# Two layer norms taken into the products behind them, and the feed-forward's bias product spread over the attentions

## Chip, cores and metric

One Trainium2 chip, all 8 cores; each core works on one of eight samples with weights of its own copy, and the cores don't talk to each other. The metric is the device time of the slowest core in microseconds.

## What is computed

Four layers follow each other on a sample `x` of 128 positions by 256 channels: a non-local block, an instance-normed attention, a transformer block (layer 2), and a recurrent block with a channel mix. The change lies in layer 2:

```
ln(x) = (x - mean) * rsqrt(var + 1e-5) * scale + bias          # over the 256 channels
h  = ln(x; ln1);  q, k, v = split(h @ w_qkv + b_qkv)
x  = x + attention(q, k, v, mask) @ w_ao + b_ao                 # 16 heads of 16
h  = ln(x; ln2);  q = h @ w_q + b_q;  k, v = split(enc @ w_kv + b_kv)
x  = x + attention(q, k, v, mask2) @ w_co + b_co
h  = ln(x; ln3)
x  = x + gelu(h @ w1 + b1) @ w2 + b2                            # 256 -> 1024 -> 256
attention: softmax(scores / sqrt(16) * mask - 10000 * (1 - mask)) @ v
```

## The kernel before

Each engine has a program of its own, in an order written out by hand, and the programs meet at semaphores. All tiles are f32 of 128 partitions; a 128x256 activation lies with the positions on the partitions, or turned, as two 128x128 halves with the channels on the partitions. `PS` is PSUM, eight banks of 512 columns. All loads are issued at the start from one queue (SyncE), in the order in which they are needed: masks, bias rows, `WO`, then `W1`, `W2` and the weights of layer 3.

A norm (`ln`, `turn_ln`, `ln_done`, `ln_turned`) goes around the engines: VectorE takes statistics (L772, L774), ScalarE the square root (L524), VectorE the reciprocal and the normalized rows `XH` (L777), TensorE turns them with two transposes (L1215), then ScalarE and VectorE each take one turned half to `LNT` with scale and bias of the channel (L532, L781). While that goes on, TensorE runs fillers, products that nobody reads (`keep_warm`, L1021). The query products follow (L1228), or the first products of the feed-forward (L1332).

In `attention`, TensorE makes four sets of scores, four heads each (L1258). VectorE masks them (L796); the fill of masked places is added by VectorE for the first and last set (L802), by GpSimd for the two between (L411). VectorE takes the maxima (L808), ScalarE the exponentials with their sums (L549). TensorE turns the probabilities a quarter at a time (L1299), VectorE copies each quarter from PSUM (`copied`, L826), and TensorE multiplies by the values (`context`, L1276). The residual, with the output bias already in it, is put into the bank of the output projection (`AO_BANK`) by a product with the identity ahead of the third quarter (L1292), and the projection adds to it (L1313). The second residual `X3B` and the third, `X4B`, are made by VectorE during the norm. The feed-forward keeps its result turned: sixteen products to four banks (L1332), GELU with the bias column from PSUM (L569), eight products with `W2` (L1338) into a bank that already holds `X4B` (L1326).

Of the kernel before, what the change touches and what calls it, by code (L numbers as in the profile page):

```python
# [16 lines left out]
P = 128  # L17
NB = 8
C = 128
# [32 lines left out]
AO_BANK = 3  # L52
CX_BANK, RBT_BANK = (0, 2), (4, 5)
# [7 lines left out]
LATE = 10  # L61
FIRST_ACT = dict(mt=1, th=2, at=3)

# [25 lines left out]
def four_layers(nc, first, cols, rows, kv_mask, bits, enc, masks, wh, wo, w_ff1, w_ff2, w3, maa_w1, maa_w2, td_w1, td_w2,  # L89
                sel, gather, out):  # L90
    with ExitStack() as stack:
# [44 lines left out]
        def rv(name):  # L136
# [11 lines left out]
        cell_act = sb("cell_act", [P, 8])  # L148
        X0S = sb("X0S", [P, N])
# [27 lines left out]
        SD = sb("SD", [P, 2, 128])  # L177
        XM = sb("XM", [P, N])
# [20 lines left out]
        XH = sb("XH", [P, 5, N])  # L199
# [5 lines left out]
        V2 = sb("V2", [P, 2, H2, 2 * D2])  # L205
        SM, PT2 = (AREA[:, i * 2 * H2 * C:(i + 1) * 2 * H2 * C].rearrange("p (a h c) -> p a h c", a=2, h=H2) for i in range(2))
# [39 lines left out]
        wh_in, wh_cross_in, rows_b_in, wo_in, masks_in, late_in, out_stored = (  # L246
            sem(s) for s in ("wh_in", "wh_cross_in", "rows_b_in", "wo_in", "masks_in", "late_in", "out_stored"))
        vq_in, mrow_in, mf_ready = sem("vq_in"), sem("mrow_in"), sem("mf_ready")
# [3 lines left out]
        pg_mm, pg_ready, mt_mm, first_act, at_mm, th_mm, y_mm, x1_ready = (  # L252
            sem(s) for s in ("pg_mm", "pg_ready", "mt_mm", "first_act", "at_mm", "th_mm", "y_mm", "x1_ready"))
        mask_ready, k_mm, kp_ready, ks_mm, ks_act = (
            sem(s) for s in ("mask_ready", "k_mm", "kp_ready", "ks_mm", "ks_act"))
        v_mm, v_ready, vsq_ready, ve_ready = sem("v_mm"), sem("v_ready"), sem("vsq_ready"), sem("ve_ready")
        q_mm, qp_ready, qs_mm, qs_act = (
            sem(s) for s in ("q_mm", "qp_ready", "qs_mm", "qs_act"))
# [64 lines left out]
        def _(sp):  # L323
# [19 lines left out]
            sp.dma_start(MASKS[:, :, :], masks[:, 0:2, :]).then_inc(masks_in, 16)  # L343
            sp.dma_start(row[:, NROW_A:NROW], rows[NROW_A:NROW].partition_broadcast(P)).then_inc(rows_b_in, 16)
            sp.dma_start(WO[:, :, :, :], wo).then_inc(wo_in, 16)
            sp.dma_start(W1[:, :, :], w_ff1).then_inc(late_in, 16)
# [15 lines left out]
        def _(pool):  # L362
# [6 lines left out]
            g.memset(V2[:, :, :, :], 0.0).then_inc(cleared, 1)  # L369

# [6 lines left out]
            g.tensor_copy(IDENT_B[:, :], IDENT[:, :]).then_inc(ident_b_ready, 1)  # L377

# [35 lines left out]
            pool.wait_ge(rows_b_in, 16)  # L414
# [8 lines left out]
            last.then_inc(v2_ready, 1)  # L423
            pool.wait_ge(fill_ready, 1)
            fills(0)
            fills(1)
# [28 lines left out]
        def _(act):  # L455
# [10 lines left out]
            act.wait_ge(mt_mm, 1)  # L466
            s.activation(MT[:, :], PS[0:CI, 1, 0:CI], ACT.Copy, scale=1.0 / N).then_inc(first_act, 1)
            act.wait_ge(cols_in, 16)
            act.wait_ge(th_mm, 1)
            s.activation(TH[:, :], PS[0:CI, 2, 0:N], ACT.Identity, bias=cv("theta_b", 0, CI)).then_inc(first_act, 1)  # L470
            act.wait_ge(at_mm, 1)
# [47 lines left out]
            s.activation(VE[:, :], PS[:, 7, 0:N], ACT.Copy).then_inc(ve_ready, 1)  # L519

            def ln_scale(i):

                act.wait_ge(ln_var, i + 1)
                s.activation(VEP[:, i:i + 1], BMV[:, i, 1:2], ACT.Sqrt, bias=(eps if i < 4 else eps_of_double)[:, :]).then_inc(ln_std, 1)  # L524

            def ln_turned(i, names):

                ln_scale(i)
                if i == 3:
                    s.activation(cell_act[:, 7:8], eps[:, :], ACT.Exp)  # L530
                act.wait_ge(ln_tr, i + 1)
                s.activation(LNT[:, i, 0, :], PS[:, TURN_BANK[0], 0:C], ACT.Identity, scale=cv(names[0]), bias=cv(names[1])).then_inc(ln_act, 1)  # L532

            def attention(a):

                act.wait_ge(qe_mm, 2 * a + 2)
                for par in range(2):
                    s.activation(QT[:, a, 2 + par, :], PS[:, 5, 0:C], ACT.Identity, scale=cv("parity", par),  # L538
                                 bias=cv(("bq_self", "bq_cross")[a], 2 + par)).then_inc(qt_act, 1)
# [21 lines left out]
            ln_turned(0, ("ln1_s", "ln1_b"))  # L561
            attention(0)
            ln_turned(1, ("ln2_s", "ln2_b"))
            attention(1)
            ln_turned(2, ("ln3_s", "ln3_b"))
            s.activation(cell_act[:, 3:4], eps[:, :], ACT.Gelu_apprx_tanh)
            for o in range(FF // P):
                act.wait_ge(ff_mm, o // 2 + 1)
                s.activation(HF[:, o, :], PS[:, 4 + o // 2, (o % 2) * C:(o % 2 + 1) * C], ACT.Gelu_apprx_tanh,  # L569
                             bias=cv("b1", o)).then_inc(ff_act, 1)  # L570
# [60 lines left out]
        def _(dve):  # L631
# [6 lines left out]
            v.memset(eps_of_double[:, :], 4 * EPS)  # L638
            v.memset(eps[:, :], EPS).then_inc(const_ready, 1)
# [13 lines left out]
            dve.wait_ge(pg_mm, 1)  # L653
# [17 lines left out]
            dve.wait_ge(k_mm, 1)  # L671
# [8 lines left out]
            dve.wait_ge(y_mm, 1)  # L680
            v.scalar_tensor_tensor(out=X1[:, :], in0=PS[:, 5, 0:N], scalar=bn[:, 2:3], in1=X0S[:, :], op0=ALU.mult,
                                   op1=ALU.add).then_inc(x1_ready, 1)
            dve.wait_ge(v_mm, 1)
# [3 lines left out]
            dve.wait_ge(q_mm, 1)  # L687
# [36 lines left out]
            dve.wait_ge(masks_in, 16)  # L724
# [45 lines left out]
            def ln(i, x, names, meanwhile=None):  # L770
# [6 lines left out]
                v.tensor_scalar(XH[:, i, :], x, BMV[:, i, 0:1], RSD[:, i:i + 1], ALU.subtract, ALU.mult).then_inc(ln_hat, 1)  # L777
                if meanwhile:
                    meanwhile()
                dve.wait_ge(ln_tr, i + 1)  # L780
                v.tensor_scalar(LNT[:, i, 1, :], PS[:, TURN_BANK[1], 0:C], cv(names[0], 1), cv(names[1], 1), ALU.mult,  # L781
                                ALU.add).then_inc(ln_dve, 1)

            def attention(a):
                dve.wait_ge(qe_mm, 2 * a + 1)
                for par in range(2):
                    v.tensor_scalar(QT[:, a, par, :], PS[:, 4, 0:C], cv("parity", par), cv(("bq_self", "bq_cross")[a], par),
                                    ALU.mult, ALU.add).then_inc(qt_dve, 1)
# [5 lines left out]
                def masked(k):  # L794
                    dve.wait_ge(sc_mm, 4 * a + k + 1)
                    v.scalar_tensor_tensor(out=SM[:, a, 4 * k:4 * k + 4, :], in0=PS[:, 4 * (k % 2):4 * (k % 2) + G, 0:C], scalar=float(D2) ** -0.5,  # L796
# [37 lines left out]
                copied(0)  # L834

# [4 lines left out]
                copied(1)  # L840
                copied(2)
# [14 lines left out]
            ln(0, X2[:, :], ("ln1_s", "ln1_b"))  # L856
            attention(0)
            after_attention = PS[:, AO_BANK, 0:N]
            dve.wait_ge(rows_b_in, 16)
            ln(1, after_attention, ("ln2_s", "ln2_b"),  # L860
               lambda: v.tensor_tensor(X3B[:, :], after_attention, rv("b_co"), ALU.add).then_inc(res_ready, 1))
            attention(1)
            ln(2, after_attention, ("ln3_s", "ln3_b"),
               lambda: v.tensor_tensor(X4B[:, :], after_attention, rv("b2"), ALU.add).then_inc(res_ready, 1))
# [15 lines left out]
            dve.wait_ge(enc_in, 16)  # L880
            for i in range(2):
                v.tensor_copy(LNX[:, 3 + i, :, 0:1], ENC[:, :, 1 - i:2 - i])  # L882
# [119 lines left out]
        def _(pe):  # L1002
# [43 lines left out]
            last.then_inc(pg_mm, 1)  # L1046
            mm(PS[:, 4, 0:N], part_of("wk"), CTX, start=True, stop=True).then_inc(k_mm, 1)
# [4 lines left out]
            last.then_inc(mt_mm, 1)  # L1052
            keep_warm(4, 7)
            pe.wait_ge(kq_in, 16)
            mm(PS[0:CI, 2, 0:N], part_of("theta"), X0, start=True, stop=True).then_inc(th_mm, 1)
            pe.wait_ge(first_act, FIRST_ACT["mt"])
            mm(PS[0:CI, 1, CI:CI + 128], MT[:, :], part_of("ww")[0:CI], start=True, stop=True).then_inc(at_mm, 1)
# [3 lines left out]
            mm(PS[:, 5, 0:N], AT[:, :], TH[:, :], start=True, stop=True).then_inc(y_mm, 1)  # L1061
# [149 lines left out]
            def turn_ln(i):  # L1211
                keep_warm((20, 14, 14, 14, 14)[i], 5)
                pe.wait_ge(ln_hat, i + 1)
                for c in range(2):
                    last = tr(PS[:, TURN_BANK[c], 0:C], XH[:, i, c * 128:(c + 1) * 128], IDENT[:, :])  # L1215
# [7 lines left out]
            def attention(a):  # L1223
# [16 lines left out]
                if a == 0:  # L1240
                    of_keys(0)
# [325 lines left out]
```

## Time and profile before

| | |
|---|---|
| median of 3 runs | 121.55 us (121.34 to 121.66) |
| the profiled execution | 121.58 us, its slowest core's span 119.8 us |
| spans of the 8 cores | 118.2 to 119.8 us, granted TensorE clock 1.000 on each |
| busy share of the span | TensorE 88%, VectorE 63%, ScalarE 55%, GpSimd 23% |

The busy share of TensorE holds the fillers. A line such as L1021 is a line of the kernel, PE is TensorE, PEld its weight loads, DVE VectorE, ACT ScalarE and POOL GpSimd. Starts are in us from the first instruction of the core. An f32 product is two instructions in these views, a transpose one.

### The profile page before, as it was taken

How to read it: one execution, taken by the hardware profiler on the slowest of the kernel's cores; microseconds unless marked ns; L12 is line 12 of the kernel's file. 1: busy time of each engine (PE TensorE's matmuls, PEld its weight loads, DVE VectorE, ACT ScalarE, POOL GpSimd, SP SyncE). 2: the span in 40 equal slices, each digit the busy share in tenths (PEclk: the TensorE clock that was granted, in tenths of full speed). 3: DMA queues.
4: the chain of work that ended last, by engine and by line, in shares of the span. 5: the costliest groups of instructions: out<-in, count | busy, mean ns of one | idle time of the engine just before them, and what ended most of it. 6: DMA issues, size and time to landing. Idle time of an engine off the chain costs nothing.

```text
span 119.8 us, 2466 instructions; the slowest of 8 cores (118.2 to 119.8 us)
## 1 busy us (share of the span) xinstructions
PE 105.7 (88%) x937; PEld 74.1 (62%) x937; DVE 75.7 (63%) x204; ACT 66.0 (55%) x184; POOL 27.2 (23%) x53
## 2 busy tenths in 40 slices
PE   6949989999999797879888889899799999998790
PEld 4835635554367475545665557698587999576480
DVE  4038769987286667995669993400719599853832
ACT  2202287888865228997365987675735634131550
POOL 4001204324740502500006910000006329100000
PEclk9999999999999999999999999999999999999999
DMA  3455899999996100000000000000000000000001
GB/s 92 65 170 151 236 307 290 306 318 324 323 321 262 77 0 0 0 0 5 0 0 0 0 5 0 0 0 0 0 5 3 0 5 5 0 0 0 0 0 44
DMA packets 4094, 9.93 MB, mean 83 GB/s; under 512 B 1041, under 2 KB 2674, under 8 KB 3698
## 3 DMA queue, kind: packets, MB, share of 16 engines
q1 hardware_dynamic: 4072, 9.77, 26.7%
q8 instruction: 7, 0.11, 0.4%
q14 instruction: 5, 0.04, 0.1%
q10 hardware_dynamic: 10, 0.00, 0.0%
HBM read 9.64 MB, written 0.13 MB: 82 GB/s over the span
## 4 chain that ended last, share of the span: by engine, by line
PE 62%; DVE 16%; ACT 10%; DMA 5%; issue 3%; POOL 1%; SPq 0%; DVEq 0%; POOLq 0%; ACTq 0%
PE PS L1021 8%; DMA row<-in_rows_dram 5%; ACT AREA L549 4%; PE PS L1137 4%; PE PS L1151 4%; PE PS L1332 3%; PE PS L1379 3%; PE PS L1338 3%; DVE AREA L796 2%; PE PS L1009 2%; DVE NMX L808 2%; PE PS L1276 2%; PE PS L1313 2%; PE PS L1109 2%; DVE XH L777 2%
## 5 line engine op out<-in xcount | busy, mean ns | idle before, releaser
L1021 PE MATMUL PS<-FILLER 128*128 128x256 bf16 x233 | 34.1, 283 | 1.6 <-POOL FILLER L368 0.9
L1021 PEld LDWEIGHTS PS<-FILLER 128*128 128x128 bf16 x233 | 21.8, 101 | 8.7 <-issue 2.3
L549 ACT ACTIVATE AREA<-AREA,NMX 128x128 f32<-128x128 f32 x32 | 12.4, 389 | 1.8 <-DVE NMX L808 1.8
L695 DVE TENSOR_REDUCE NMX<-PS 128x2 f32<-128x512 f32 x16 | 10.3, 683 | 1.0 <-PE PS L1109 0.9
L502 ACT ACTIVATE AREA<-PS 128x512 f32<-128x512 f32 x16 | 9.0, 596 | 2.4 <-PE PS L1137 2.0
L411 POOL TENSOR_TENSOR AREA<-AREA,FILL 128x512 f32<-128x512 f32 x4 | 5.0, 1272 | 20.8 <-DVE AREA L796 20.8
L1299 PE MATMUL PS<-IDENT,AREA 128*128 128x128 f32 x32 | 5.2, 285 | 1.8 <-ACT AREA L549 1.8
L796 DVE SCALAR_TENSOR_TENSOR AREA<-PS,MASKS 128x512 f32<-128x512 f32 x8 | 5.5, 686 | 1.6 <-PE PS L1258 1.5
L436 POOL TENSOR_TENSOR WORK<-WORK,SX 128x256 f32<-128x256 f32 x2 | 1.4, 724 | 21.2 <-ACT WORK L584 21.2
L549 ACT ACTIVATION_READ_ACCUMULATOR AREA<-AREA,NMX 128x1 f32 x32 | 6.0, 189 | 0.0
L1299 PEld LDWEIGHTS PS<-IDENT,AREA 128*128 128x128 f32 x32 | 3.4, 141 | 4.0 <-ACT AREA L549 4.0
L808 DVE TENSOR_REDUCE NMX<-AREA 128x4 f32<-128x512 f32 x8 | 5.5, 684 | 0.5 <-POOL AREA L411 0.5
L1137 PE MATMUL PS<-QS,KS 64*128 64x256 bf16 x32 | 5.5, 272 | 0.2 <-ACT QS L496 0.2
L1109 PE MATMUL PS<-KS,QS 64*128 64x256 bf16 x32 | 5.0, 271 | 0.3 <-ACT QS L488 0.2
L532 ACT ACTIVATE LNX<-PS,col 128x128 f32<-128x128 f32 x5 | 2.3, 455 | 5.3 <-PE PS L1215 5.3
L1258 PE MATMUL PS<-KT,QT 32*128 32x128 f32 x64 | 4.0, 320 | 1.1 <-ACT QT L538 0.9
L882 DVE COPY LNX<-ENC 128x2 f32<-128x2 f32 x2 | 0.2, 167 | 7.4 <-PE PS L1338 7.4
L1151 PE MATMUL PS<-AREA,VV 128*32 128x256 f32 x64 | 4.9, 390 | 0.0
L920 DVE TENSOR_TENSOR_SCAN AREA<-WORK,PS 128x512 f32<-128x512 f32 (+1 forms) x5 | 4.8, 989 | 0.0
L1258 PEld LDWEIGHTS PS<-KT,QT 32*128 32x128 f32 x64 | 2.6, 182 | 2.7 <-issue 2.5
L476 ACT ACTIVATE KS<-PS,col 128x512 bf16<-128x512 f32 x3 | 2.0, 691 | 4.1 <-PE PS L1036 4.1
L1137 PEld LDWEIGHTS PS<-QS,KS 64*128 64x128 bf16 x32 | 1.8, 94 | 3.7 <-ACT AREA L502 1.8
(276 smaller groups left out, 230.4 us busy)
## 6 DMA issues: line engine op xcount, KB each, us to landing
W<-in_w_ff_dram SPq DMA_DIRECT2D x2, 1024.0 KB, 15.1
W<-in_w_dram SPq DMA_DIRECT2D x1, 2048.0 KB, 17.0
WH<-in_wh_dram SPq DMA_DIRECT2D x2, 768.0 KB, 13.0
SEL<-in_sel_dram SPq DMA_DIRECT2D x1, 704.0 KB, 17.4
row<-in_rows_dram SPq DMA_DIRECT2D x1, 640.0 KB, 15.9
WO<-in_wo_dram SPq DMA_DIRECT2D x1, 512.0 KB, 15.5
BITS<-in_bits_dram SPq DMA_DIRECT2D x2, 192.0 KB
fst<-in_first_dram SPq DMA_DIRECT2D x1, 256.0 KB, 2.9
```

The costliest lines, as they stand in the source:

```text
L411: g.tensor_tensor(SM[:, a, hs, :], SM[:, a, hs, :], FILL[:, a, :].unsqueeze(1).to_broadcast([P, 4, C]), ALU.add).then_inc(sc_filled, 1)
L502: s.activation(PT[:, h, :, :], pair(3 + h % 2), ACT.Exp, scale=float(D1) ** -0.5).then_inc(t_exp, 1)
L549: last = s.activation(SM[:, a, h, :], SM[:, a, h, :], ACT.Exp, bias=NMX2[:, a, h:h + 1], accum_out=RS2[:, a, n:n + 1])
L695: v.tensor_reduce(NMX[:, :, h], pair(h % 3), AX.X, ALU.max, negate=True).then_inc(s_max, 1)
L796: v.scalar_tensor_tensor(out=SM[:, a, 4 * k:4 * k + 4, :], in0=PS[:, 4 * (k % 2):4 * (k % 2) + G, 0:C], scalar=float(D2) ** -0.5, in1=MASK ...
L808: v.tensor_reduce(NMX2[:, a, 4 * k:4 * k + 4], SM[:, a, 4 * k:4 * k + 4, :], AX.X, ALU.max, negate=True).then_inc(sc_nmax, 1)
L1021: mm(pair(bank)[:, 0, :].rearrange("p (r n) -> p r n", r=2), FILLER[:, :], FILLER[:, :].unsqueeze(1).to_broadcast([P, 2, P]), start=True, ...
L1109: last = mm(PS[:, h % 3, q * N:(q + 1) * N], QS[r:r + ROWS1, m, q * 128:(q + 1) * 128], KS[r:r + ROWS1, m, :], start=True, stop=True)
L1137: last = mm(PS[:, 3 + h % 2, k * N:(k + 1) * N], KS[r:r + ROWS1, m, k * 128:(k + 1) * 128], QS[r:r + ROWS1, m, :], start=True, stop=True)
L1151: last = mm(PS[32 * i:32 * i + 32, 6 + j % 2, (j // 2) * N:(j // 2 + 1) * N], VV[:, k, VC * h:VC * h + 32], PT[:, h, k, :], start=(k == 0) ...
L1258: last = mm(PS[:, 4 * (t % 2) + g, 0:C], QT[32 * g:32 * g + 32, a, t, :], KT[32 * g:32 * g + 32, a, t // 2, :], start=True, stop=True)
L1299: last = tr(PS[:, bank, g * C:(g + 1) * C], SM[:, a, 4 * k + g, :], IDENT[:, :])
```

## The change

The norms `ln2` and `ln3` are no longer applied to rows. With `x` centred over the channels, `ln(x) @ w` is `((x_centred * scale) @ w) / std + bias @ w`:

- The output projection runs twice: as rows into `AO_BANK`, as before, for the statistics and the residual; and turned, from `WOC`, a centred copy of `WO`, with the centred residual `X2BC` or `X3BC`, into `XT_BANK`, so that the channels lie on the partitions and no transpose is needed. ScalarE scales one turned half, VectorE the other (`ln_folded`).
- `1/std` of `ln2` comes in as the scale of the masking of the scores (with the 1/4 of the heads folded in). What the biases give, `ln2_b @ w_q + b_q`, is made once (`LQ`), and added to the queries as a product with a diagonal of the standard deviations (`query_bias`).
- `1/std` of `ln3` is spread over the partitions by a product of ones with a diagonal, and VectorE multiplies each group of the feed-forward by it into `U`, which GELU then reads. The bias column `ln3_b @ w1 + b1` (`FB`) is made in three pieces (`ff_bias`): ahead of the self-attention, in the self-attention and in the cross-attention, in part in the place of fillers. The second and third piece go to `AO_BANK`.
- ScalarE takes the row sums of `WO` and of two bias rows by activations with a sum. GpSimd centres `WO` and the residuals, makes `X3B`, and the diagonal of `b_q`.
- The product that puts `X4B` into its bank goes from ahead of the `W1` products to behind them. The copies of two `ENC` columns go ahead of the wait for the feed-forward. The waits for masks, rows and `WO` become one (`mid_in`), `W1` gets one of its own, and eight semaphores of the first layers become one counter.

The diff, cut to its core (renamed waits and declarations left out):

```diff
-AO_BANK = 3
-CX_BANK, RBT_BANK = (0, 2), (4, 5)
+AO_BANK, XT_BANK = 3, (4, 6)
+CX_BANK, RBT_BANK = (0, 2), (5, 5)
+FB_OF = ((0, 1, 2), (3, 4, 5), (6, 7))
+FB_N = 64
...
# GpSimd
+            step(g.tensor_tensor(BQS[:, :], col[:, o:o + 4:2], col[:, o + 1:o + 4:2], ALU.add))
+            for e in range(2):
+                last = g.tensor_scalar(DBQ[:, e, :], IDENT[:, :], BQS[:, e:e + 1], None, ALU.mult)
...
+            def residual_centred(a, to, x):
+                g.tensor_scalar(to, x[:, :], BMV[:, a, 0:1], MB[:, a:a + 1], ALU.subtract, ALU.add).then_inc(centred_ready, 1)
+            def wo_centred(a):
+                pool.wait_ge(row_means, a + 2)
+                for c in range(2):
+                    last = g.tensor_scalar(WOC[:, a, c, :], WO[:, a, c, :], WOM[:, a, c:c + 1], None, ALU.add)
+                last.then_inc(centred_ready, 1)
+            pool.wait_ge(row_means, 1)
+            residual_centred(0, X2BC, X2B)
+            wo_centred(0)
             pool.wait_ge(fill_ready, 1)
             fills(0)
+            wo_centred(1)
+            pool.wait_ge(res_copied, 1)
+            g.tensor_tensor(X3B[:, :], XN[:, :], rv("b_co"), ALU.add).then_inc(res_ready, 1)
+            pool.wait_ge(res_ready, 1)
+            residual_centred(1, X3BC, X3B)
             fills(1)
# ScalarE
+            for i, name in enumerate(("b_ao", "b_co")):
+                last = s.activation(JUNK[:, i, :], rv(name), ACT.Copy, scale=-1.0 / N, accum_out=MB[:, i:i + 1])
...
+            def ln_folded(i, name):
+                act.wait_ge(ln_tr, LN_TR[i][0])
+                s.activation(LNT[:, i, 0, :], PS[:, XT_BANK[0], 0:C], ACT.Copy, scale=cv(name)).then_inc(ln_act, 1)
+                ln_scale(i)
+                if i == 1:
+                    s.activation(XN[:, :], PS[:, AO_BANK, 0:N], ACT.Copy).then_inc(res_copied, 1)
...
             ln_turned(0, ("ln1_s", "ln1_b"))
+            s.activation(LQ[:, :], PS[:, 1, 0:N], ACT.Copy, scale=float(D2) ** -0.5).then_inc(lq_ready, 1)
+            for a in range(2):
+                for c in range(2):
+                    last = s.activation(JUNK[:, 2 + 2 * a + c, :], WO[:, a, c, :], ACT.Copy, scale=-1.0 / N, accum_out=WOM[:, a, c:c + 1])
+                last.then_inc(row_means, 1)
             attention(0)
...
-                act.wait_ge(ff_mm, o // 2 + 1)
+                act.wait_ge(ff_scaled, o // 2 + 1)
+                act.wait_ge(fb_ready, 3)
+                s.activation(HF[:, o, :], U[:, o, :], ACT.Gelu_apprx_tanh, bias=FB[:, o:o + 1]).then_inc(ff_act, 1)
# VectorE
+            def ff_bias(n):
+                dve.wait_ge(folded_mm, FOLDED_MM["ff_bias"][n])
+                v.tensor_tensor(FB[:, os[0]:os[-1] + 1], PS[:, (0, AO_BANK, AO_BANK)[n], 0:len(os) * FB_N:FB_N], col[:, o:o + len(os)],
+                                ALU.add).then_inc(fb_ready, 1)
+            def ln_folded(i, x, name, scaled):
+                step(v.bn_stats(BST[:, i, :], x))
+                v.bn_aggr(BMV[:, i, :], BST[:, i, :]).then_inc(ln_var, 1)
+                dve.wait_ge(ln_tr, LN_TR[i][1])
+                v.tensor_scalar(LNT[:, i, 1, :], PS[:, XT_BANK[1], 0:C], cv(name, 1), None, ALU.mult).then_inc(ln_dve, 1)
+                dve.wait_ge(ln_std, i + 1)
...
+                    v.tensor_scalar(DIAG[:, i - 1, :], IDENT[:, :], VEP[:, i:i + 1], None, ALU.mult).then_inc(ln_hat, 1)
+                    step(v.reciprocal(RSD[:, i:i + 1], VEP[:, i:i + 1]))
...
+                                           scalar=RSD[:, 1:2] if a else float(D2) ** -0.5,
...
                 copied(0)
+                if a == 1:
+                    ff_bias(2)
...
                 copied(1)
+                if a == 0:
+                    ff_bias(1)
                 copied(2)
...
+            step(v.tensor_copy(RSDB[:, :], PS[:, 2, 0:C]))
+            for j in range(FF // N):
+                dve.wait_ge(ff_mm, j + 1)
+                v.tensor_tensor(U[:, 2 * j:2 * j + 2, :], half(4 + j, 0), RSDB[:, :].unsqueeze(1).to_broadcast([P, 2, C]),
+                                ALU.mult).then_inc(ff_scaled, 1)
+                if j == 0:
+                    v.tensor_tensor(X4B[:, :], after_attention, rv("b2"), ALU.add).then_inc(res_ready, 1)
# TensorE
+            def ff_bias(n, os, bank, done):
+                for o in os:
+                    for c in range(2):
+                        last = mm(PS[:, bank, i * FB_N:(i + 1) * FB_N], W1[:, c, o * P:(o + 1) * P],
+                                  cv("ln3_b", c).to_broadcast([P, FB_N]), start=(c == 0), stop=(c == 1))
             def turn_ln(i):
-                keep_warm((20, 14, 14, 14, 14)[i], 5)
+                if i == 0:
+                    for c in range(2):
+                        mm(PS[:, 1, 0:N], cv("ln2_b", c).to_broadcast([P, P]), weight(3, c), start=(c == 0), stop=False)
+                    for e in range(2):
+                        last = mm(PS[:, 1, e * P:(e + 1) * P], ONESF[:, :], DBQ[:, e, :], start=False, stop=(e == 1))
+                    pe.wait_ge(w1_in, 16)
+                    ff_bias(0, FB_OF[0], 0, True)
+                keep_warm((4, 14, 14, 14, 14)[i], 5)
...
+                def query_bias(e):
+                    mm(PS[:, 4 + e, 0:C], block_of(LQ, e), DIAG[:, 0, :], start=False, stop=True).then_inc(qe_mm, 1)
...
-                keep_warm((0, 8)[a], 3)
+                if a == 0:
+                    ff_bias(1, FB_OF[1][0:2], AO_BANK, False)
+                else:
+                    ff_bias(2, FB_OF[2], AO_BANK, True)
...
                     if k == 1:
-                        keep_warm(4, AO_BANK)
+                        if a == 0:
+                            ff_bias(1, FB_OF[1][2:], AO_BANK, True)
+                        else:
+                            keep_warm(2, 4)
+                        mm(PS[:, XT_BANK[0], 0:C], block_of((X2BC, X3BC)[a], 0), IDENT[:, :], start=True, stop=False)
                     if k == 2:
+                        pe.wait_ge(fb_ready, a + 2)
...
                 pe.wait_ge(rb_ready, a + 1)
+                pe.wait_ge(ct_ready, 2 * a + 1)
                 sums_turned(1)
+                mm(PS[:, XT_BANK[1], 0:C], block_of((X2BC, X3BC)[a], 1), IDENT[:, :], start=True, stop=False)
                 context(3).then_inc(cx_mm, 1)
...
+                after_context(0)
+                after_context_turned(0, 0)
+                pe.wait_ge(ct_ready, 2 * a + 2)
+                after_context(1).then_inc(ao_mm, 1)
+                after_context_turned(0, 1).then_inc(ln_tr, 1)
+                after_context_turned(1, 0)
+                last = after_context_turned(1, 1)
+                last.then_inc(ln_tr, 1)
...
-            turn_ln(1)
-            turn_ln(2)
...
             for o in range(FF // P):
+                if o == 2:
+                    pe.wait_ge(ln_hat, 3)
+                    mm(PS[:, 2, 0:C], ONESF[:, :], DIAG[:, 1, :], start=True, stop=True).then_inc(folded_mm, 1)
...
+            pe.wait_ge(res_ready, 2)
+            mm(PS[:, 0, 0:N], IDENT[:, :], X4B[:, :], start=True, stop=False)
```

## Rows read from the trace of the kernel before

**Rows 1.** Chain that ended last, 52 to 62: start us, us, engine, line

```profile
...
52.94 0.61 DVE AREA L826
...
55.74 1.20 PE PS L1313 x4
...
56.97 0.43 DVE BST L772
...
57.44 0.19 DVE BMV L774
...
59.81 1.13 PE PS L1228 x8
...
61.27 0.48 PE PS L1258 x8
...
```

**Rows 2.** The same chain, 69 to 84

```profile
...
69.33 0.66 PE PS L1299 x4
...
72.51 1.19 PE PS L1313 x4
...
76.67 3.69 PE PS L1332 x32
...
80.36 3.47 PE PS L1338 x16
...
83.86 0.24 DVE LNX L882 x2
...
```

**Rows 3.** Timeline, TensorE: start us, us, line, operation, count

```profile
...
37.80 2.35 PE L1021 MATMUL PS<-FILLER 128*128 128x256 bf16 x20
...
52.30 0.66 PE L1299 MATMUL PS<-IDENT,AREA 128*128 128x128 f32 x4 [0.45 <-ACT AREA L549]
...
```

**Rows 4.** Timeline, VectorE

```profile
...
40.19 0.61 DVE L777 TENSOR_SCALAR XH<-X,BMV,RSD 128x256 f32<-128x256 f32 x1
...
50.17 0.68 DVE L802 TENSOR_TENSOR AREA<-AREA,FILL 128x512 f32<-128x512 f32 x1
...
```

**Rows 5.** The page's 40 slices of the span: GB/s moved

```profile
...
GB/s 92 65 170 151 236 307 290 306 318 324 323 321 262 77 0 0 0 0 5 0 0 0 0 5 0 0 0 0 0 5 3 0 5 5 0 0 0 0 0 44
...
```

**Rows 6.** Timeline, ScalarE; in brackets idle time before

```profile
...
43.51 0.46 ACT L538 ACTIVATE QT<-PS,col 128x128 f32<-128x128 f32 x1 [1.72 <-PE PS L1228]
...
44.74 0.37 ACT L543 ACTIVATE KT<-PS,col 128x128 f32<-128x128 f32 x1 [0.77 <-PE PS L1235]
...
```

**Rows 7.** Groups by line, 37.5 to 56.9: busy us, mean ns

```profile
...
L549 ACT ACTIVATE AREA<-AREA,NMX 128x128 f32<-128x128 f32 x16 | 6.2, 387 | 0.5 <-DVE NMX L808 0.5
...
L549 ACT ACTIVATION_READ_ACCUMULATOR AREA<-AREA,NMX 128x1 f32 x16 | 3.0, 187 | 0.0
...
```

**Rows 8.** Timeline, GpSimd and VectorE, 89.5 to 104.5

```profile
...
90.38 0.43 DVE L895 TENSOR_TENSOR WORK<-WORK,LNX 128x256 f32<-128x256 f32 x1
...
92.34 0.72 POOL L436 TENSOR_TENSOR WORK<-WORK,SX 128x256 f32<-128x256 f32 x1
...
92.34 1.00 DVE L895 TENSOR_TENSOR WORK<-WORK,LNX 128x256 f32<-128x256 f32 x1
...
```

**Rows 9.** Timeline, GpSimd

```profile
...
32.35 1.24 POOL L402 TENSOR_SCALAR XN<-XM,MOM 128x256 f32<-128x256 f32 x1
...
39.78 0.88 POOL L422 TENSOR_TENSOR V<-VE,row 128x128 f32<-128x128 f32 x2
...
47.03 2.50 POOL L411 TENSOR_TENSOR AREA<-AREA,FILL 128x512 f32<-128x512 f32 x2 [6.37 <-DVE AREA L796]
...
66.47 0.69 POOL L430 TENSOR_SCALAR QS<-MW,col 128x160 f32<-128x160 f32 x1
...
```

**Rows 10.** Groups by line, VectorE, whole span

```profile
...
L781 DVE TENSOR_SCALAR LNX<-PS,col 128x128 f32<-128x128 f32 x5 | 2.1, 411 | 1.3 <-PE PS L1215 1.3
...
L664 DVE SCALAR_TENSOR_TENSOR KRES<-PS,col,KP 128x256 f32<-128x256 f32 x1 | 0.5, 484 | 0.0
...
```

**Rows 11.** Timeline, VectorE, 56 to 90

```profile
...
68.45 0.68 DVE L826 COPY AREA<-PS 128x512 f32<-128x512 f32 x1
...
```

More of the change, by code:

```diff
@@ L60 @@
 STACK_BANK = ((2, 3, 4, 5), (0, 1, 6, 7))
-LATE = 10
+LATE = 9
+FIRST_MM = {name: i + 1 for i, name in enumerate(("pg", "k", "mt", "th", "at", "y", "v", "q"))}
 FIRST_ACT = dict(mt=1, th=2, at=3)
+FOLDED_MM = dict(query_bias=1, ff_bias=(2, 3, 4), deviations=5)
+FB_OF = ((0, 1, 2), (3, 4, 5), (6, 7))
+FB_N = 64
+LN_TR = (1, (2, 3), (4, 5), 6, 7)
+CENTRED = dict(residual_self=1, wo_self=2, wo_cross=3, residual_cross=4)
 COLS = {}
@@ L148, in four_layers @@
         cell_act = sb("cell_act", [P, 8])
+        eps_16 = sb("eps_16", [P, 1])
+        ONESF = sb("ONESF", [P, P])
+        BQS = sb("BQS", [P, 2])
+        DBQ = sb("DBQ", [P, 2, P])
+        MB = sb("MB", [P, 2])
+        WOM = sb("WOM", [P, 2, 2])
+        RSDB = sb("RSDB", [P, C])
+        FB = sb("FB", [P, FF // P])
         X0S = sb("X0S", [P, N])
@@ L177, in four_layers @@
         SD = sb("SD", [P, 2, 128])
+        X2BC, X3BC, LQ = (x[:, :, :].rearrange("p q n -> p (q n)") for x in (MN, EX, SD))
+        DIAG = SQ
+        WOC = KS[:, :, :].rearrange("p m n -> p (m n)").bitcast(F32).rearrange("p (a c n) -> p a c n", a=2, c=2)
         XM = sb("XM", [P, N])
@@ L342, in _ @@
             sp.dma_start(WH[:, :, 0:3 * N], wh[:, :, 0:3 * N]).then_inc(wh_in, 16)
[L343 to L346, printed above, removed]
+            sp.dma_start(MASKS[:, :, :], masks[:, 0:2, :]).then_inc(mid_in, 16)
+            sp.dma_start(row[:, NROW_A:NROW], rows[NROW_A:NROW].partition_broadcast(P)).then_inc(mid_in, 16)
+            sp.dma_start(WO[:, :, :, :], wo).then_inc(mid_in, 16)
+            sp.dma_start(W1[:, :, :], w_ff1).then_inc(w1_in, 16)
             sp.dma_start(W2[:, :, :], w_ff2).then_inc(late_in, 16)
@@ L537, in attention @@
                 for par in range(2):
-                    s.activation(QT[:, a, 2 + par, :], PS[:, 5, 0:C], ACT.Identity, scale=cv("parity", par),
-                                 bias=cv(("bq_self", "bq_cross")[a], 2 + par)).then_inc(qt_act, 1)
+                    if a == 0:
+                        s.activation(QT[:, a, 2 + par, :], PS[:, 5, 0:C], ACT.Identity, scale=cv("parity", par),
+                                     bias=cv("bq_self", 2 + par)).then_inc(qt_act, 1)
+                    else:
+                        s.activation(QT[:, a, 2 + par, :], PS[:, 5, 0:C], ACT.Copy, scale=cv("parity", par)).then_inc(qt_act, 1)
                     if a == 0 and par == 0:
@@ L856, in _ @@
             ln(0, X2[:, :], ("ln1_s", "ln1_b"))
+            ff_bias(0)
             attention(0)
             after_attention = PS[:, AO_BANK, 0:N]
-            dve.wait_ge(rows_b_in, 16)
-            ln(1, after_attention, ("ln2_s", "ln2_b"),
-               lambda: v.tensor_tensor(X3B[:, :], after_attention, rv("b_co"), ALU.add).then_inc(res_ready, 1))
+            dve.wait_ge(mid_in, 48)
+            ln_folded(1, after_attention, "ln2_s", False)
             attention(1)
-            ln(2, after_attention, ("ln3_s", "ln3_b"),
-               lambda: v.tensor_tensor(X4B[:, :], after_attention, rv("b2"), ALU.add).then_inc(res_ready, 1))
+            ln_folded(2, after_attention, "ln3_s", True)
+            dve.wait_ge(folded_mm, FOLDED_MM["deviations"])
+            step(v.tensor_copy(RSDB[:, :], PS[:, 2, 0:C]))
[5 more added lines that the diff above has]
+                    v.tensor_tensor(X4B[:, :], after_attention, rv("b2"), ALU.add).then_inc(res_ready, 1)
+            dve.wait_ge(enc_in, 16)
+            for i in range(2):
+                v.tensor_copy(LNX[:, 3 + i, :, 0:1], ENC[:, :, 1 - i:2 - i])
             dve.wait_ge(ff2_mm, 1)
@@ L1045, in _ @@
                 last = mm(PS[:, 0, j * 128:(j + 1) * 128], CTX[:, j * 128:(j + 1) * 128], part_of("w_pg"), start=True, stop=True)
-            last.then_inc(pg_mm, 1)
-            mm(PS[:, 4, 0:N], part_of("wk"), CTX, start=True, stop=True).then_inc(k_mm, 1)
+            last.then_inc(first_mm, 1)
+            mm(PS[:, 4, 0:N], part_of("wk"), CTX, start=True, stop=True).then_inc(first_mm, 1)
             keep_warm(9, 7)
@@ L1060, in _ @@
             pe.wait_ge(first_act, FIRST_ACT["at"])
-            mm(PS[:, 5, 0:N], AT[:, :], TH[:, :], start=True, stop=True).then_inc(y_mm, 1)
+            mm(PS[:, 5, 0:N], AT[:, :], TH[:, :], start=True, stop=True).then_inc(first_mm, 1)
             keep_warm(5, 7)
```

144 lines of the change are left out of this document (92 added, 52 removed).

## The prediction

> **What bounds the kernel now.** I read the chain of work that ended last first, in order of time. From the end of the last context product of the self-attention it runs through one engine after another: output projection, statistics, square root, normalized rows, transposition, scale and bias, query products; 4.07 us pass from 55.74 to 59.81 [rows 1]. The same sequence stands ahead of the feed-forward, and behind it sixteen and then eight matmuls, until the sum is used at 83.86, 11.35 us after 72.51 [rows 2]. Inside the self-attention the chain lies on VectorE up to 53.55 (the copy of the second quarter of the turned probabilities, 52.94 plus 0.61) [rows 1]; the timeline of TensorE shows that engine ahead of it, with the transposes of the third quarter already issued at 52.30 [rows 3]. So a product added there is free until it makes TensorE wait for VectorE, while every microsecond cut in the two norms is a microsecond of the end.
>
> Prices of TensorE: eight f32 matmuls of 256 columns take 3.47, 0.43 each, sixteen of 128 columns 3.69, 0.23 each; a transpose is one pass instead of two, 0.11, and four of them end 0.66 after their start, so a result is usable some 0.2 after the last issue [rows 2].
>
> **Ahead of the self-attention: 0.** TensorE gives 16 of 20 fillers (20 are 2.35) for two products of 256 columns (0.86), two of 128 (0.46), and six with 64 columns. No row has 64 columns with a full weight load: between half of 0.23 and 0.23 each, 0.7 to 1.4. With four fillers (0.47) that is 2.5 to 3.2 from 37.80, so 40.3 to 41.0; the normalized rows are done at 40.80 [rows 3, 4]. Cost 0 to 0.2; I take 0. W1 must be there: behind it in the load queue lie 4.2 MB by their shapes, 13 us at 320 GB/s, and the traffic ends at about 41, so it lands at about 28 [rows 5]; masks, rows and WO, now one wait, are queued ahead of it.
> ScalarE makes the folded query bias and four row sums of WO ahead of its first query copy. It was idle 1.72 before 43.51, so it is free at 41.79. An activation of 128 columns with its sum takes 0.39, and 0.19 more if the reading of the sum doesn't overlap the next one; for 256 columns I add 0.1. Five of them are 2.4 to 3.4: done at 44.2 to 45.2. The next copy, of the keys, waits for TensorE until 44.74, and the query copy takes 0.46: free up to 44.3, otherwise up to 0.9 [rows 6, 7]. The 0.39 is a mean of back-to-back activations, so I take 0. ScalarE's two bias sums fall into its wait for the statistics, GpSimd's ones and its diagonal into that engine's early waits.
>
> **Self-attention: +1.35.** VectorE adds three bias columns of the feed-forward behind the copy that ends at 53.55, and TensorE may not write the residual into the same bank before that. The small addition costs 0.2 (nearest row: 0.19 for a 128x2 result [rows 1]). Then stand in line what used to be done by then: residual 0.43, four transposes 0.44. A turned residual product of 0.22 comes between the last two context products, and a wake-up of 0.06. Sum 0.2 + 0.06 + 0.43 + 0.44 + 0.22 = 1.35. Low end 0.9 if the last two terms fit under VectorE's later copies, high end 1.6 if the copies they delay come last.
>
> **The port: +0.2.** GpSimd gets the centring of WO for both attentions, two centred residuals and X3B. A VectorE operation on two SBUF tensors took 0.43 alone and 1.00 when it began together with a GpSimd one of 0.72: it ended 0.28 after that one [rows 8]. So the two exclude each other. The second centring of WO is queued right behind the fills, which end at 49.53 (47.03 plus 2.50); two instructions. A GpSimd tensor_scalar took 0.69 for 160 columns with one scalar and 1.24 for 256 with two [rows 9]; I take 1.0 for these, with 256 and one. The first holds the port until 50.5. VectorE's own fill (two SBUF tensors) starts at 50.17 [rows 4], reads a little later, and is on the chain. Cost 0.2; 0 if an instruction takes 0.7, 0.5 at 1.24; 1.2 if both go first, the rival below. The first centring of WO falls on VectorE's earlier fill, behind which VectorE waits for ScalarE's copies anyway: 0.
> The Trainium skill (SBUF — State Buffer, section SBUF: two separate sides) says that the port pair which VectorE and GpSimd share is an exclusive lock for a whole instruction, and that the second comer fully blocks. The 1.00 against 0.43 agrees; by that rule work added on GpSimd isn't free though the engine is mostly idle, and without it the sum would be 0.2 lower.
>
> **Norm behind the self-attention: -1.71, then +0.25.** Two projections now feed two kinds of banks: rows 0.43, a turned block 0.22, rows 0.43, and three turned blocks behind. The statistics start 1.08 plus 0.2 after the projection's first issue, and the aggregate ends 0.66 after their start (57.63 against 56.97 [rows 1]). By then the turned halves are there, and VectorE scales the second in 0.38 (an estimate: 0.41 with two scalars in a column [rows 10], here one). With 0.1 of wake-ups the query products are issued 2.43 after the projection, 2.36 in the chain's counting (which starts at the context's end), against 4.07. Square root, copy of the sum and diagonal run beside them. Query products to scores took 1.46 (59.81 to 61.27); with two bias products it is 4 x 0.23 + 2 x 0.22 + three fillers of 0.12 = 1.71: +0.25.
>
> **Cross-attention: +0.3.** The masking takes its scale from a column; VectorE took 0.484 for 256 columns with such a scalar, 0.43 without [rows 8, 10]; two of these lie ahead of the first maximum: +0.1. The wait for the bias columns here comes behind the first quarter's copy (68.45 plus 0.68 less overlap, and 0.2 for the addition [rows 11]), so the residual runs at 69.3 and the transposes at 69.75 instead of 69.33 [rows 2]. Behind them TensorE waits for the last exponentials, which swallow part: 0 to 0.4, I take 0.2. X3B and its centred copy move to GpSimd into a stretch without fills, and are used a whole quarter later: 0, with some 3 us of cover.
>
> **Norm, feed-forward, next norm: -0.98 and -0.2.** 2.36 to the first W1 product, 3.69 for the sixteen, 0.22 for the product that spreads the deviations, 0.43 for the residual X4B, which used to run in the norm's shadow, 3.47 for W2 and 0.2 of tail: 10.37 against 11.35. GELU now waits for VectorE's scaling, 0.4 a group; the last group is ready some 0.7 behind the last W1 product and its two activations 0.8 later, and TensorE needs them 3.0 behind (residual and six W2 products). Hidden; an excess would be late one to one. The two ENC copies of 0.24 leave the path ahead of the statistics [rows 2]: 0.2.
>
> **Sum**: 1.35 + 0.2 - 1.71 + 0.25 + 0.3 - 0.98 - 0.2 = -0.79. The profiled execution took 121.58 us (span 119.8, 1.8 around it), beside a median of 121.55: 121.58 - 0.79 = 120.79, rounded 120.8.
>
> **Rivals.**
> *GpSimd keeps the port* (slower). If its queued instruction goes ahead of a waiting VectorE one, the centred residual, queued behind the value products that end at 40.66, holds back the normalized rows (40.19) by 0.9 to 1.24, and the second centring holds VectorE's fill 1.0 more than in my sum: +2.0, 122.8. It is slower from 1.15 more than my sum on. For it: GpSimd's queued instructions follow each other without a gap [rows 4, 9]. Against: in the row of 1.00 VectorE went on at the first end it waited for, though another GpSimd instruction was due [rows 8]. 0.13.
> *The cross-attention pays the wait as the self-attention does* (no change): if the copies end last there too, 1.1 instead of 0.2: 121.7. Against: ScalarE's exponentials lead there. 0.17.
> *Row sums on ScalarE late* (no change): +0.7, 121.5, if their readings don't overlap. Against: the mean of 0.39. 0.07.
> *The wait in the self-attention is hidden*: 1.13 less, 119.7. Against: the order on VectorE is fixed. 0.08.
>
> **How the numbers follow.** The forecast holds 0.55, with a range of its own of 120.2 to 121.3 from the ends above. A measurement can tell 0.3%, 0.36 us, from no change: below 121.19 lie most of the forecast (0.49) and the hidden wait, 0.57; within, the dear wait, most of the late sums and a rest, 0.23; above 121.91 the kept port and rests of the others, 0.20. The range for 8 in 10 leaves out the kept port and half of the hidden wait: 119.9 to 121.9.
>
> **What would show it.** Right: TensorE idle for VectorE's small addition ahead of the residual product near 53.7; 2.4 us from output projection to query products and to W1; W2 one residual product behind the last W1. Wrong: a VectorE fill near 50.2 longer than 0.9, normalized rows later than 41, a first query copy on ScalarE behind 44.4, a W2 product waiting for GELU, or a granted clock below its upper level in the norms, where fillers are gone.

## The result, and the profile after

The changed kernel took 122.97 us (122.34 to 123.14 in 4 runs) beside 121.54 us of the kernel before (121.34 to 121.66): ratio 1.0107, 95% interval 1.0076 to 1.0138. It is slower by 1.4 us, where 0.8 us faster was forecast and the range ended at 121.9. The profiled execution took 123.14 us, with a span of 121.4 us on core 2, the slowest. The ratios here leave out executions that took over 1.5% more than the fastest of their kernel: one of wait_before (125.15 us), one of short_fill (123.58) and some of the kernel before.

The first thing to read is the clock. In the kernel before, it was 1.000 on every core. The row of the page's 40 slices of the span (3.04 us each) that gives the granted clock in tenths of full speed has a dip in the slices from 51.6 to 57.7:

```profile
PEclk9999999999999999985999999999999999999999
```

The second view is the chain of the same core, from VectorE's copies in the self-attention to the first scores of the cross-attention (start and length in us, engine, line). L929 is the copy of a quarter of the turned probabilities, L865 the addition of the bias columns, L1447 the residual, L1454 the transposes, L1425 the context products, L1465 the turned residual, L1470 and L1474 the projection as rows and turned, L1362 the query products, L1404 the scores.

```profile
53.13 0.60 DVE AREA L929
53.73 0.08 DVE FB L865
53.81 0.04 issue
53.85 1.22 PE PS L1447 x2
55.08 0.85 PE PS L1454 x4
55.93 1.01 PE PS L1425 x16
...
58.39 0.22 PE PS L1465 x2
...
58.97 0.63 PE PS L1470 x2
...
61.45 0.68 PE PS L1362 x4
...
63.36 0.48 PE PS L1404 x8
```

From the end of the second quarter's copy to the projection it is now 5.24 us (53.73 to 58.97); it was 2.19 (53.55 to 55.74 [rows 1]). The wait for the addition is where it was forecast. But the two residual matmuls, counted at 0.43 in the sum, take 1.22 here, and the transposes 0.85 in place of 0.44. The timeline of TensorE has the idle time ahead of that product in brackets:

```profile
51.28 0.60 PE L1454 MATMUL PS<-IDENT,AREA 128*128 128x128 f32 x4
53.85 1.22 PE L1447 MATMUL PS<-X2B,IDENT 128*128 128x256 f32 x2 [1.98 <-DVE FB L865]
```

TensorE stood still for 1.98 us, and what it did then ran at about half speed. The view of busy time by stretch shows it (columns: stretch, its length, busy time of TensorE, of its weight loads, VectorE, ScalarE and GpSimd with counts, granted clock, DMA share, GB/s). Core 2:

```profile
54.00:56.00 2.00, 2.00 (x10) 1.38 (x14) 0.03 (x1) 0.00 (x0) 0.00 (x0) 0.50 0.00 0
56.00:58.00 2.00, 2.00 (x29) 1.22 (x26) 1.41 (x5) 0.55 (x2) 0.00 (x0) 0.73 0.00 0
```

0.50 is the lower of the two levels, 1.2 GHz in place of 2.4. Core 0 of the same execution had the same wait and kept the upper one:

```profile
54.00:56.00 2.00, 1.93 (x25) 1.47 (x26) 0.77 (x3) 0.20 (x2) 0.00 (x0) 1.00 0.00 0
```

Its chain over the same place:

```profile
53.34 0.60 DVE AREA L929
53.94 0.08 DVE FB L865
54.02 0.04 issue
54.07 0.70 PE PS L1447 x2
54.77 0.44 PE PS L1454 x4
55.20 0.57 PE PS L1425 x16
...
57.72 0.63 PE PS L1470 x2
```

That is 3.78 us from the copy to the projection, 1.59 more than before; core 2 lost another 1.46. The other cores of this execution fall into the same two groups: the same stretch takes 3.8 on the three whose clock stayed at 1.000 (cores 0, 3 and 7) and 5.2 to 5.3 on the five where it fell, all behind an idle 1.97 to 1.99. In the four executions the mean clock lay at 0.986 or less on 22 of 32 cores, and the slowest core was one of these each time. As the metric is the slowest of eight, an idle stretch that costs the clock on most cores costs it in every run. The clock is not all that spreads the cores: core 3 kept it and still had a span of 121.2, because it was late before the attention began (its normalized rows start at 41.69, those of core 2 at 40.39).

Behind that place, on core 2: 4.07 us from projection to query products have become 2.48 (58.97 to 61.45), 1.46 to the scores 1.91, 11.24 of cross-attention 11.78 (63.36 to 75.14). The end of the layer (L1498 are the products with W1, L1503 the residual X4B, L1507 the products with W2, L848 the statistics of the next norm):

```profile
75.14 0.63 PE PS L1470 x2
...
77.58 1.13 PE PS L1498 x8
...
81.61 0.43 PE PS L1503 x2
82.05 3.47 PE PS L1507 x16
85.54 0.43 DVE BST L848
```

10.40 us from the projection to the next norm's statistics, against 11.59 (72.51 [rows 2] to 84.10, where the two copies that begin at 83.86 let the statistics go). The sum, in this order: self-attention +3.05, norm -1.59, query products to scores +0.45, cross-attention +0.54, the rest -1.19, together +1.26; with the 0.18 by which this core was later at 53.73 it is +1.44, where the two profiled executions are 1.56 apart.

### The profile page after: what moved, and what is told of

Its sections match the earlier page's. It is cut to its first block, busy times and chain, and to the rows that moved or that the text cites. A ratio compares the mean times of both kernels' runs of the same rounds, so it can differ in the third digit from the quotient of the medians.

```text
span 121.4 us, 2538 instructions; the slowest of 8 cores (118.0 to 121.4 us)
## 1 busy us (share of the span) xinstructions
PE 107.8 (89%) x948; PEld 78.8 (65%) x948; DVE 77.0 (63%) x212; ACT 68.8 (57%) x198; POOL 36.0 (30%) x64
## 4 chain that ended last, share of the span: by engine, by line
PE 67%; DVE 16%; DMA 5%; ACT 5%; issue 2%; POOL 2%; SPq 0%; DVEq 0%; POOLq 0%; ACTq 0%
PE PS L1135 9%; DMA row<-in_rows_dram 5%; PE PS L1251 4%; PE PS L1265 4%; DVE NMX L911 3%; PE PS L1498 3%; PE PS L1548 3%; DVE AREA L898 3%; PE PS L1507 3%; PE PS L1425 2%; PE PS L1123 2%; POOL AREA L439 2%; PE PS L1223 2%; PE PS L1362 2%; PE PS L1454 2%
## 5 line engine op out<-in xcount | busy, mean ns | idle before, releaser
L1135 PE MATMUL PS<-FILLER 128*128 128x256 bf16 x178 | 27.5, 286 | 1.9 <-POOL FILLER L389 0.9
L1135 PEld LDWEIGHTS PS<-FILLER 128*128 128x128 bf16 x178 | 16.6, 103 | 8.1 <-issue 2.4
L1454 PE MATMUL PS<-IDENT,AREA 128*128 128x128 f32 x32 | 5.4, 295 | 0.4 <-ACT AREA L617 0.4
L929 DVE COPY AREA<-PS 128x512 f32<-128x512 f32 x6 | 4.1, 686 | 2.4 <-PE PS L1454 2.4
L1454 PEld LDWEIGHTS PS<-IDENT,AREA 128*128 128x128 f32 x32 | 4.2, 156 | 1.1 <-ACT AREA L617 0.6
L1404 PE MATMUL PS<-KT,QT 32*128 32x128 f32 x64 | 4.0, 320 | 0.9 <-ACT QT L604 0.9
L461 POOL TENSOR_SCALAR KS<-WO,WOM 128x256 f32<-128x256 f32 x4 | 4.0, 999 | 1.0 <-ACT AREA L635 1.0
L413 POOL CAST NMP<-NMX 128x4 bf16<-128x4 f32 x7 | 1.4, 200 | 9.5 <-DVE NMX L771 9.5
L1404 PEld LDWEIGHTS PS<-KT,QT 32*128 32x128 f32 x64 | 2.6, 182 | 2.5 <-issue 2.5
L1330 PE MATMUL PS<-col,W 128*128 128x64 f32 x32 | 4.1, 271 | 0.1
```

Of the source, the lines that this page charges most:

```text
L1135: mm(pair(bank)[:, 0, :].rearrange("p (r n) -> p r n", r=2), FILLER[:, :], FILLER[:, :].unsqueeze(1).to_broadcast([P, 2, P]), start=True, ...
L1404: last = mm(PS[:, 4 * (t % 2) + g, 0:C], QT[32 * g:32 * g + 32, a, t, :], KT[32 * g:32 * g + 32, a, t // 2, :], start=True, stop=True)
L1454: last = tr(PS[:, bank, g * C:(g + 1) * C], SM[:, a, 4 * k + g, :], IDENT[:, :])
```

## Experiments

The theory after the two traces: the wait of TensorE for the small addition costs 1.6 us, which would by itself have made the change worth nothing; the fall of the granted clock behind it costs another 1.45. Its rival: the change adds more work than was counted (32 bias matmuls, 8 turned residual matmuls, 16 turned projection matmuls), and the clock is incidental. All ratios are to the kernel before, on the same chip.

**Bias products in a bank of their own, no wait: own_bank.** Both later pieces go to bank 0, VectorE adds them ahead of its first copy, and the residual waits for nobody.

```diff
-                    ff_bias(1, FB_OF[1][0:2], AO_BANK, False)
+                    ff_bias(1, FB_OF[1][0:2], 0, False)
...
-                        pe.wait_ge(fb_ready, a + 2)
...
+                ff_bias(a + 1)
                 copied(0)
```

> The bias products of both attentions go to PSUM bank 0, which nobody needs before the first context product, and VectorE adds them ahead of its first copy; so TensorE puts the residual into its bank without waiting. Theory A (the wait of TensorE for VectorE's small addition, and the fall of the granted clock that follows this idle stretch, cost 1.6 plus 1.5 us in the self-attention and about 0.4 in the cross-attention): 122.97 - 3.5 = 119.5 us, 119.1 to 120.0, clock 1.000 on all cores. Rival B (the added products, row sums and GpSimd work cost it, the wait is only where they show): not under 122.0.

120.05 us, ratio 0.9895 (0.9865 to 0.9925). All the added work is still there, so the rival falls. The time is 0.5 us above the theory's figure and just above its range. The traces show 0.4 of this: the copy's end to the projection still takes 2.40 (54.62 to 57.02), 0.21 more than in the kernel before, as the turned residual product stays, which the theory had counted with the wait; and the cross-attention went from 11.78 to 11.57 (61.41 to 72.98), 0.21 where 0.4 was counted. In its timeline the residual L1443 runs at once and the clock is 0.996 or more on every core:

```profile
52.08 0.60 PE L1450 MATMUL PS<-IDENT,AREA 128*128 128x128 f32 x4
52.52 0.60 PE L1443 MATMUL PS<-X2B,IDENT 128*128 128x256 f32 x2
```

**The same for the self-attention alone: own_bank_self.** The cross-attention keeps its bank and its wait (`if a == 1: pe.wait_ge(fb_ready, 3)`).

> The same for the self-attention alone; the cross-attention waits as in the changed kernel. Theory A: 119.9 us (119.5 to 120.5), clock 1.000, the difference to the one without both waits being 0.2 to 0.6. Rival B: not under 122.3.

120.04 us, 0.9882 (0.9855 to 0.9909): the loss lies in the self-attention. The wait in the cross-attention, expected at 0.2 to 0.6, costs less than these times can tell; the traces have 0.20 (11.77 here, 60.85 to 72.62, against 11.57). TensorE is idle for only 0.84 ahead of it in the changed kernel, and the clock stays up there.

**Fillers in the wait, everything else as changed: fill_wait.**

```diff
                     if k == 2:
+                        keep_warm((17, 0)[a], 0)
                         pe.wait_ge(fb_ready, a + 2)
```

> Only 17 fillers of TensorE ahead of the wait in the self-attention, which last about 1.8 us and leave the wait and all the work as they are. Theory A: the granted clock stays at its upper level on all cores and the time falls by what the low clock cost, 1.45 us: 121.5 (121.1 to 122.0). If the fall of the clock is harmless, because VectorE leads there anyway, 122.9 as before.

121.53 us, 1.0003 (0.9982 to 1.0024), and a clock of 0.995 or more on every core of every run. Work that nobody reads, added to the kernel, makes it 1.3 us faster by the two ratios. Its timeline has no bracket ahead of the residual, and the chain of its slowest core has 3.77 us from the copy's end to the projection (53.55 to 57.32), as core 0 above:

```profile
51.52 2.02 PE L1135 MATMUL PS<-FILLER 128*128 128x256 bf16 x17
53.67 0.70 PE L1448 MATMUL PS<-X2B,IDENT 128*128 128x256 f32 x2
```

**The addition earlier, same bank, same wait: early_add.** VectorE adds ahead of the first quarter's copy in both attentions.

```diff
+                ff_bias(a + 1)
                 copied(0)
-                if a == 1:
-                    ff_bias(2)
...
                 copied(1)
-                if a == 0:
-                    ff_bias(1)
                 copied(2)
```

> Only VectorE's order: the small addition goes ahead of its first copy in both attentions; the bank and TensorE's wait stay. TensorE would be idle some 0.6 us instead of 2.0. Theory A: 120.2 us (119.7 to 120.7) and no fall of the clock. Rival B, that it is the added work: not under 122.5.

119.94 us, 0.9879 (0.9844 to 0.9914); once more beside the last version below, 120.16 us, 0.9887 (0.9848 to 0.9925). So the place in VectorE's queue of an instruction of 0.15 us decides between 1% slower and 1% faster. TensorE waits 0.41 for the addition, off the path; the chain goes from the second quarter's copy to the context products again:

```profile
52.67 0.07 DVE FB L865
...
53.70 0.61 DVE AREA L929
54.31 0.04 issue
54.36 0.43 PE PS L1422 x8
...
56.72 0.63 PE PS L1467 x2
```

**The wait alone, in the kernel before: wait_before.** Nothing of the change; one wait more.

```diff
                     if k == 2:
+                        if a == 0:
+                            pe.wait_ge(p_out, 2)
```

> The kernel before, with one wait more and nothing else: in the self-attention TensorE's residual product waits for VectorE's copy of the second quarter, as in the changed kernel it waits for the small addition behind that copy. No bias product, no addition, no folded norm. Wait and clock fall together: the residual product, four transposes and what they delay come 1.2 us later (the measured 1.6 of the changed kernel less the small addition and the turned residual product), and the granted clock falls on most cores as TensorE sits idle for 2 us, another 1.45: 124.0 us (123.5 to 124.4), ratio 1.02. If the fall of the clock belongs to what the change adds around the wait: 122.7 us (122.4 to 123.0). If the wait was hidden and the added work is what costs: 121.5 us.

124.77 us, 1.0228 (1.0177 to 1.0278), 2.8 us more than before by the ratio, a little over the 2.5 expected. On the profiled core 1 the residual L1294 and what follows look as in the changed kernel, behind an idle 2.17; copy's end to projection is 5.00 us (53.56 to 58.56):

```profile
53.61 0.94 PE PS L1294 x2
54.55 0.85 PE PS L1301 x4
55.41 1.01 PE PS L1276 x16
...
58.56 1.19 PE PS L1315 x4
```

Core 6 kept the clock there and needed 3.48, as cores 0 and 7 did; the other four needed 4.80 to 5.00. So a late wait alone, without any of the added work, does this damage: 1.29 by itself, and up to 1.52 more by the clock.

**How much filling it takes: short_fill.** 8 fillers in place of the 17.

> The changed kernel with 8 fillers (0.12 us each, 0.94) ahead of the wait, where the version with 17 took 121.5 us. Half of the idle stretch of 2 us is left. If only the whole stretch lets the granted clock fall: 121.5 us (121.2 to 121.9) and a mean granted clock of 1.00 on all cores. If half of it does too: 122.9 us (122.5 to 123.2) and 0.98 on most cores.

121.54 us, 1.0000 (0.9969 to 1.0031). The clock was 0.996 or more on 95 of the 96 cores of 12 executions. The other one had 0.983 and was the slowest of the execution of 123.58 us; where in the span its clock fell was not recorded, so a rare fall behind the shorter wait is not excluded. In the profiled execution an idle 1.10 ahead of the residual is left, and the residual behind it takes 0.70, as at the upper level:

```profile
54.20 0.70 PE L1448 MATMUL PS<-X2B,IDENT 128*128 128x256 f32 x2 [1.10 <-DVE FB L865]
```

**Two costs that are left in the cross-attention: lean_queries and fixed_scale**, both on early_add. `keep_warm((0, 3)[a], 0)` becomes `keep_warm((0, 0)[a], 0)`; and `scalar=RSD[:, 1:2] if a else float(D2) ** -0.5` becomes the constant alone, so this version leaves the norm's scale out.

> The version with the small additions ahead of the first copies, without the three fillers between the cross-attention's query products and its scores (that version took 119.9 us). If TensorE itself holds the scores back, as the step from query products to scores was costed (0.36 for three fillers): 119.65 us (119.4 to 119.8 beside 119.9). If VectorE's first query copy holds them back anyway: the same as that version. If the granted clock needs the fillers: 120.5 us or more.

> The version with the small additions ahead of the first copies, where the cross-attention's maskings take a constant for their scale in place of the column with the reciprocal deviations; so the scores are not scaled by the norm. If the column is what makes a masking of 512 elements 0.75 in place of 0.69 us: the four maskings are 0.06 shorter each, three of them on the chain, 119.75 us (119.6 to 119.85 beside 119.9). If the column costs nothing: the same time and 0.75 a masking.

119.47 us, 0.9819 (0.9791 to 0.9848), and 119.74 us, 0.9847 (0.9820 to 0.9874). Both are a little lower than early_add's two ratios, which come from other chips, so the traces have to say by how much. Without the three fillers, query products to scores take 1.58 us (58.68 to 60.26), in early_add 1.90 (59.21 to 61.11): 0.32. With the constant the cross-attention takes 11.44 (60.64 to 72.08), in early_add 11.57 (61.11 to 72.68): 0.13. The chain of lean_queries:

```profile
58.68 0.68 PE PS L1359 x4
...
60.26 0.48 PE PS L1401 x8
```

A masking with the constant and with the column, in the group rows of the changed kernel (minimum, median and maximum in ns), and behind them all eight maskings of fixed_scale:

```profile
L898 DVE SCALAR_TENSOR_TENSOR AREA<-PS,MASKS x4: 680/686/692, 44.3 to 49.1; 128x512 f32<-128x512 f32 x4
L898 DVE SCALAR_TENSOR_TENSOR AREA<-PS,RSD,MASKS x4: 742/747/752, 63.9 to 68.1; 128x512 f32<-128x512 f32 x4
...
L898 DVE SCALAR_TENSOR_TENSOR AREA<-PS,MASKS x8: 680/686/693, 44.3 to 65.3; 128x512 f32<-128x512 f32 x8
```

**Fewer fillers in the norms too: lean_norms**, beside early_add again. `keep_warm(4, 5)` in `ln_done` becomes `keep_warm((4, 2, 2)[i], 5)` on top of lean_queries.

> The version with the small additions ahead of the first copies once more, beside the next one on one chip: 0.988 of the time of the kernel before, about 120.0 us, as it took the first time; if that was the chip of that day, anything from 0.983 to 0.993.

> The same without the three fillers between the cross-attention's query products and its scores, and with two fillers in place of four ahead of the query products and of the W1 products. The three were worth 0.32 us in the trace; the other four end within 0.1 us of the scaled halves that the products wait for, so they are worth 0.1 in all at most: 0.3 to 0.4 us less than the version beside it. If the granted clock falls where fillers are taken out of the norms: 120.5 us or more, with less than 1.00 in the stretch behind one of them.

119.99 us, 0.9880 (0.9833 to 0.9926): 0.17 us below its neighbour, less than the 0.3 to 0.4 expected and less than the two intervals can tell apart. The chain has the 0.3 (1.57 us from query products to scores) and nothing from the norms: the products wait for VectorE's scaled half in place of a filler. The clock held. How much of the 0.32 the time keeps stays open: the ratios differ by 0.6% between two chips and by 0.1% on one.

## Why the prediction was wrong, step by step

**The step that failed is "Self-attention: +1.35".** It measured +3.05. The place, the cause and the order were right: TensorE waits for VectorE's small addition behind the second copy, and residual, transposes and the turned residual stand in line behind it. Of the 1.70 that were missing, 1.46 are the granted clock; wait_before and fill_wait show this part by itself (1.52 on a core, 1.3 in the time). The prediction looked at the clock only in the norms, where the fillers were taken out, and never asked how long TensorE would stand still in the wait that it put on the path. The number was at hand: in the timeline of before, the residual starts at 51.25, 2.3 us ahead of the end of the copy (53.55) for which it was now to wait:

```profile
51.25 0.60 PE L1292 MATMUL PS<-X2B,IDENT 128*128 128x256 f32 x2
```

The other 0.24 is the wait proper, 1.59 for 1.35, read on core 0: addition and wake-up took 0.13 against 0.26, but the residual 0.70 up to the first transpose against 0.43; eight context matmuls, which used to run ahead of the copy's end and now add 0.14, were left out; 0.04 of issue was there before.

The range failed with that step. Its high end for the step, 1.6, held for a core at the upper clock; no rival had the lower one. Without the fall the kernel is where it was (fill_wait, 0.0), so even then "0.8 us faster" would have been wrong. Without the wait on the path the rest of the sum comes near: the rival in which the wait is hidden gave 119.7, and own_bank_self, which makes its condition true, took 120.04.

**Front and row sums, 0 each: right.** The transposes of the first norm start at 41.05, as the fourth filler ends. But a pass with 64 columns costs about what one with 128 does (0.11): the twelve passes of the six products take 1.29 in the chain's counting, 0.107 each, near the upper end that was given, 1.4. ScalarE's first query copy starts at 43.75 against 43.51 [rows 6], 0.2 later as everything on that core is, and directly behind the last sum: no slack is left there, but the rival of late sums (44.4 or later) did not come true.

**The port, +0.2: 0 in its place.** VectorE's fill took 0.68 as before [rows 4]; GpSimd's pair of centrings took 2.13, where the first pair had taken 1.83:

```profile
43.15 1.83 POOL L461 TENSOR_SCALAR KS<-WO,WOM 128x256 f32<-128x256 f32 x2 [1.04 <-ACT AREA L635]
...
49.71 2.13 POOL L461 TENSOR_SCALAR KS<-WO,WOM 128x256 f32<-128x256 f32 x2
...
50.36 0.68 DVE L905 TENSOR_TENSOR AREA<-AREA,FILL 128x512 f32<-128x512 f32 x1
```

It was GpSimd that lost 0.3, in the second instruction of that pair (1.23, where the other three took 0.92 to 0.93), and nobody needed its result soon. The Trainium skill (SBUF — State Buffer, section SBUF: two separate sides) says that whichever of the two engines starts first gets the shared pair for the whole instruction. GpSimd's second instruction, which began while VectorE's fill ran, agrees. VectorE's fill does not: it began at 50.36, 0.27 ahead of the recorded end of GpSimd's first instruction (50.63), and was no longer than alone; why stays open. The rival in which GpSimd keeps the port is refuted by the same rows and by the normalized rows, which took 0.61 as before and ended at 41.00; that its time, 122.8, is near the one measured is chance.

**Norm behind the self-attention, -1.71: -1.59.** Right but for 0.1. **Query products to scores, +0.25: +0.45.** The two bias products add 0.22 each and nothing else changed. The sum had put the four query products at 0.23 each, though the row of before has 1.13 for them [rows 1]: a mean over a long row of back-to-back products doesn't hold for the first ones behind a wait (the first two of the four take 0.68 here, the other two 0.45). The three fillers behind them do hold the scores back, 0.32 (lean_queries), but they did so before.

**Cross-attention, +0.3: +0.54.** The column as scale costs 0.13 in place of 0.1; the wait 0.21 (11.78 against 11.57 in early_add and in own_bank) in place of 0.2. The turned residual product between the last context products, 0.22, was counted in the self-attention and forgotten here; with it the three terms give 0.56. The rival in which the cross-attention pays as the self-attention does had the path right, which here runs through VectorE's copies and the addition (70.77 to 71.44), but not the price: 0.21 in place of 1.1.

**Norm, feed-forward, next norm, -0.98 and -0.2: -1.19.** Right, and GELU held nothing up: W2 follows the residual directly (81.61 to 82.05).

## What to carry to other kernels

A wait put on TensorE has two prices: what is queued behind it, and the clock it comes back with; so work out how long the engine will have been idle when the wait ends, and read the granted clock of every core, because one slow core of eight sets the time. When an instruction must wait for a small product of another engine, ask first where that product stands in the other engine's queue: moving the addition ahead of two copies turned 1.1% slower into 1.2% faster. A filler in a wait that can't be moved gives back the clock but not the wait.

## What the runs showed that was not expected

- Behind an idle stretch of about 2 us (1.98 on the profiled core of the changed kernel, 2.17 of wait_before) TensorE's mean granted clock was 0.986 or less on 22 of 32 cores in the changed kernel and on 38 of 48 in wait_before; with 8 fillers in the stretch (idle 1.10) it was so on one of 96. Cores with the same idle time differed: core 3 kept the clock behind 1.99, core 5 lost it behind 1.97.
- An f32 pass of 64 columns with weights of its own took 0.107 us, about as long as one of 128 (0.11). By these rows, bias columns 64 wide save next to nothing beside 128; the wider version was not run.
- A masking of 512 elements costs 0.06 us more with a column as its scale than with a constant (0.747 against 0.686).
